# A sparse graph attention kernel: another order of the degree-sorted tiles, records loaded by another queue, second ranks computed earlier

**Trace summary.** The page is one execution under the profiler, slowest core; times in us unless marked ns, Lnnn a source line. Parts: engine busy times, 40 slices in busy tenths (PEclk is TensorE's granted clock), DMA queues, the critical chain, the costliest instruction groups (busy, mean ns, idle before and its releaser), DMA issues. The chain is left out here.

```text
span 967.3 us, 8291 instructions
## 1 busy us (share of the span) xinstructions
PE 619.0 (64%) x2112; PEld 336.9 (35%) x2112; DVE 590.7 (61%) x1575; ACT 284.8 (29%) x590; POOL 581.7 (60%) x571
## 2 busy tenths in 40 slices
PE   3888884777611334899266878794409668286763
PEld 3544442444311332555143445441204223032321
DVE  4589998899958155898437787775133444324331
ACT  4566552556300011335023425344011111101110
POOL 7888830140671477776547777714663777777772
PEclk9998896979855766999597889998659898788887
DMA  9999999899976519775537777614542666556662
GB/s 305 296 350 347 345 365 394 300 332 371 313 210 122 119 38 312 206 210 158 165 94 207 203 206 205 207 44 163 166 116 84 187 202 188 157 158 191 183 184 95
DMA packets 97381, 205.59 MB, mean 213 GB/s; under 512 B 23736, under 2 KB 25525, under 8 KB 97330
## 3 DMA queue, kind: packets, MB, share of 16 engines
q0 software_dynamic: 39008, 110.48, 39.2%
q1 hardware_dynamic: 53714, 85.89, 26.6%
q10 hardware_dynamic: 4608, 8.65, 2.5%
HBM read 183.90 MB, written 28.37 MB: 219 GB/s over the span
## 5 line engine op out<-in xcount | busy, mean ns | idle before, releaser
L1001 POOL DMA_INDIRECT arena<-table,idx_all x188 | 188.2, 1001 | 108.4 <-issue 56.0
L1373 PE MATMUL bank<-arena 128*128 128x512 f32 x312 | 164.0, 685 | 92.2 <-DMA arena<-table,idx_all 65.9
L1043 POOL DMA_INDIRECT arena<-table,idx_all x156 | 157.4, 1009 | 59.7 <-issue 43.3
L1454 DVE FIND_INDEX8 arena<-ones,arena 128x8 uint32<-128x520 f32 x256 | 177.4, 694 | 0.0
L1257 PE MATMUL bank<-arena 128*128 128x512 f32 x256 | 137.2, 685 | 32.1 <-ACT arena L1080 32.1
L1298 PE MATMUL bank<-ident,arena 128*128 128x128 f32 x752 | 94.1, 285 | 66.5 <-DVE arena L1567 66.5
L1373 PEld LDWEIGHTS bank<-arena 128*128 128x128 f32 x312 | 67.0, 222 | 189.1 <-issue 149.0
L1298 PEld LDWEIGHTS bank<-ident,arena 128*128 128x128 f32 x752 | 88.5, 148 | 86.2 <-DVE arena L1567 79.5
L961 POOL DMA_INDIRECT pair_adj<-in_adj_dram,pair_idx x80 | 102.0, 1275 | 25.4 <-issue 24.5
L1748 DVE TENSOR_TENSOR bank<-bank,x_all 128x512 f32<-128x512 f32 x32 | 22.3, 697 | 140.4 <-PE bank L1373 140.3
L1567 DVE TENSOR_TENSOR arena<-arena,bank 128x2048 f32<-128x2048 f32 (+8 forms) x32 | 105.2, 3287 | 1.1
(11 more groups left out here) (212 smaller groups left out, 831.1 us busy)
## 6 DMA issues: line engine op xcount, KB each, us to landing
arena<-in_adj_dram SPq DMA_DIRECT2D x31, 2048.0 KB, 15.7
table<-arena ACTq DMA_DIRECT2D x32, 264.0 KB
x_all<-in_x_dram SPq DMA_DIRECT2D x32, 256.0 KB, 12.4
arena<-table,idx_all POOLq DMA_INDIRECT x344, 3.7
arena<-in_adj_dram SPq DMA_DIRECT2D x2, 1024.0 KB, 6.8
score_dram<-zeros SPq DMA_DIRECT2D x8, 256.0 KB, 5.7
score_in<-score_dram SPq DMA_DIRECT2D x8, 256.0 KB, 3.4
pair_adj<-in_adj_dram,pair_idx POOLq DMA_INDIRECT x80, 6.3
```

The source lines that it names most:

```text
L1001: g.indirect_dma_start(ring[:, at + k, :], None, table0, bass.IndirectOffsetOnAxis(ap=idx_all[:, s, column:column + 1], axis=0), bounds_ch ...
L1043: g.indirect_dma_start(ring[:, RING1[s] + k, 0:D], None, table1, bass.IndirectOffsetOnAxis(ap=idx_all[:, s, k:k + 1], axis=0), bounds_chec ...
L1373: last = mm(bank[t % 4][:], edge_diag[t % 2][:, k, :], ring[:, RING1[t] + k, 0:D], start=(k == 0), stop=(k == caps(t) - 1))
L1454: found_at = v.max_index(found[u][:, g, :], ones8[:], adj_sb[b][:, g, :])
```

**Starting point.**

| | us |
|---|---|
| median of 3 runs (lowest, highest) | 969.48 (967.25, 971.74) |
| the profiled execution | 969.07 |
| its span | 967.3 |
| TensorE busy | 619.0 |
| VectorE busy | 590.7 |
| GpSimd busy | 581.7 |
| ScalarE busy | 284.8 |
| layer 0 gathers, L1001, 188 | 188.2 |
| layer 1 gathers, L1043, 156 | 157.4 |

**Computes.**

```python
h = relu(layernorm(x)); x = x + L0(h, adj)     # x 4096 x 512, f32
h = relu(layernorm(x)); x = x + L1(h)
# L0: adj 4096 x 4096, about 0.1% ones plus the diagonal, 8 heads of 64
Wh = einsum('nf,hfd->hnd', x, W)
e = leaky_relu((Wh @ a1)[:, :, None] + (Wh @ a2)[:, None, :], 0.2)
h = elu(softmax(where(adj > 0, e, -9e15)) @ Wh)
out = relu(relu(relu(enc @ W1.T + b1) @ W2.T + b2) @ W3.T + b3) @ W4.T + b4
# L1: q, k of 10000 pairs (sub, obj); att = (q * k).sum(-1) / 8
scores.at[:, sub, obj].set(att); masked by the adjacency; diagonal 1e-7
out = softmax(scores, axis=2).sum(axis=0) / 8 @ inst_feature
```

**Change tried.**

```diff
--- before.py
+++ after.py
@@ -36,8 +36,9 @@
 GT = TILES // GROUPS
 GN = GT * P
 SORTED_CAPS = (15, 8, 7, 6, 6, 5, 5, 4, 4, 4, 3, 3, 3, 2, 2, 1)
-PLACE = tuple(min(2 * s + 1, 2 * GT - 2 - 2 * s) for s in range(GT))
-CAPS = tuple(SORTED_CAPS[PLACE.index(i)] for i in range(GT))
+PLACE = (tuple(max(GT - 1 - 2 * s, 2 * s - GT) for s in range(GT)),
+         tuple((min(2 * s + 1, 2 * GT - 2 - 2 * s) + GT // 2) % GT for s in range(GT)))
+CAPS = tuple(SORTED_CAPS[PLACE[g].index(i)] for g in range(GROUPS) for i in range(GT))
 NCLASS = SLOTS + 1
 RECW = SLOTS + 1
 NATW = SLOTS + 2
@@ -55,7 +56,7 @@
 
 
 def caps(s):
-    return CAPS[s % GT]
+    return CAPS[s]
 
 
 def loads(s):
@@ -895,8 +896,6 @@
                 if t == 2:
                     sp.wait_ge(dummy_made, 3)
                     sp.dma_start(table0_rows[TILES], dummy).then_inc(dummy_stored, 16)
-                if t == 26:
-                    load_records(0)
             sp.wait_ge(rank_ready, GROUPS)
             sp.dma_start(w1_sb, w1t.rearrange("(k p) n -> p k n", p=P)).then_inc(weights2_in, 16)
             sp.dma_start(w2_sb, w2t.rearrange("(k p) n -> p k n", p=P)).then_inc(weights2_in, 16)
@@ -1132,6 +1131,9 @@
                 turn_copy(t)
                 if t >= 1:
                     copy_table(t - 1)
+                if t == 26:
+                    act.wait_ge(rec_stored[0], 16 * GT)
+                    act.dma_start(rec[:, 0:GT, :], rec_groups[0]).then_inc(rec_in, 16)
             copy_table(TILES - 1)
 
             def probabilities(t):
@@ -1511,9 +1513,12 @@
                 seq(v.tensor_scalar(rank_lo, rank_i, P - 1, None, ALU.bitwise_and))
                 link(v.tensor_scalar(rank_hi, rank_i, 7, None, ALU.logical_shift_right))
 
-                link(v.tensor_scalar(place_end, rank_hi, -2.0, float(2 * GT - 2), ALU.mult, ALU.add))
-                link(v.tensor_scalar(place, rank_hi, 2.0, 1.0, ALU.mult, ALU.add))
-                link(v.tensor_tensor(place, place, place_end, ALU.min))
+                link(v.tensor_scalar(place_end, rank_hi, -2.0, float((GT - 1, 2 * GT - 2)[n]), ALU.mult, ALU.add))
+                link(v.tensor_scalar(place, rank_hi, 2.0, float((-GT, 1)[n]), ALU.mult, ALU.add))
+                link(v.tensor_tensor(place, place, place_end, (ALU.max, ALU.min)[n]))
+                if n == 1:
+                    link(v.tensor_scalar(place_end, place, GT / 2, float(-GT), ALU.is_ge, ALU.mult))
+                    link(v.scalar_tensor_tensor(out=place, in0=place, scalar=GT / 2, in1=place_end, op0=ALU.add, op1=ALU.add))
                 position = node[:, group(n), SLOTS + 1]
                 link(v.scalar_tensor_tensor(out=position, in0=rank_lo, scalar=float(GT), in1=place,
                                             op0=ALU.mult, op1=ALU.add))
@@ -1538,7 +1543,7 @@
                     degrees(0)
                 if t == 19:
                     ranks(0)
-                if t == 27:
+                if t == 25:
                     indices(0)
             for k in range(SEG - 1):
                 neighbours(TILES - 1, k)
@@ -1672,6 +1677,8 @@
             for i in range(TILES + 18):
                 if i < TILES:
                     scale(i)
+                if i == 0:
+                    ranks(1)
                 if i + 1 < TILES:
                     exponents(i + 1)
                 if 1 <= i <= TILES:
@@ -1680,8 +1687,6 @@
                     add_to_x(i - 10)
                 if i >= 14 and (i - 14) % QUAD == 0 and (i - 14) // QUAD < QUADS:
                     norm((i - 14) // QUAD)
-                if i == 0:
-                    ranks(1)
                 if i == 3:
                     hits_count()
                 if i == 5:
```

**Predicted.** Layer 0 after the scan was taken as bound by GpSimd, about 1.3 us per gather, with ring-slot waits at full length on the path. Sum: 969.5 + 12 - 1.4 - 2 = 978 us, range 959 to 989 us.

**Outcome.** The kernel now needs 2.6% more time.

The changed kernel takes 993.04 us, median of 4 runs (992.32 to 994.96), against 968.37 us before (965.92 to 971.74): ratio 1.0255, 95% interval 1.0219 to 1.0292. It is slower by 24.7 us. The work is the same: the busy times of the engines differ by less than 1% (TensorE's weight loads, which overlap its matmuls, by 1.6%), but the span grew from 967.3 to 990.5 us.

The account below looks back on a forecast made before the run.

Parts of the forecast that it names:

- The direction and the mechanism of layer 0: Layer 0 after the scan: GpSimd's gathers set the pace, changed waits for ring slots count at full length; slower, chance 0.57.
- The gain at the start: Layer 0, tile 3: its wait for the slots of tile 1 goes, gain 28.5 us; ring starts at most 1.4 us sooner.
- The waits of layer 0: Layer 0 ring waits in 26 slots: 64 us in the new order against 51.6 before, 12 us more.
- Layer 1: Layer 1: 11.7 us wait behind tile 1 goes, tile 15 waits about 6 us; together about -2 us.
- The step: Layer 1 part of the forecast: fewer gathers before the first output, last tile six slots instead of four; about -2 us together.
- The way to the other side: Layer 0: small tiles come through in 8 to 10 us, not 16, waits nearly vanish; 958 us; faster 0.27.

Follow-up runs that it names:

- the three moves: Kernel before, old tile order, with record load on ScalarE's queue, indices after tile 25 and ranks ahead of tile 1's exponents: 960.28 us, ratio 0.9895.

**Why the prediction was wrong.**

The main cause of the 24.7 us is the new order of the tiles in a ring of 26 slots. It makes GpSimd, which issues one gather each 1.3 us and sets the pace, wait 70.2 us for ring slots in layer 0, where it waited 51.6 us before, and it adds 6.1 us of waits in layer 1. With the order alone changed the kernel took 996.25 us; with the old order and all the rest of the change 960.28 us; and with the whole change and one slot more, so that the sixteen-slot tile fits behind its predecessor, 955.64 us, while the same slot gave the kernel before nothing (968.35 us).

- **The direction and the mechanism of layer 0 were right.** The forecast said slower, because the layout in 26 slots sends four tiles back onto slots that are still in use. The trace shows those four waits there and no other long one.
- **The gain at the start came whole.** The wait of 28.5 us at tile 3, for slots of the sixteen-slot tile 1, was forecast to go, and it went. The ring was to start at most 1.4 us sooner; it started 2.7 us sooner. GpSimd then waited 12.8 us for the table, so that the x gathers, 14.7 us earlier, brought little more.
- **The waits of layer 0 were mis-sized.** The forecast was 64 us in all, 12 more than before; measured were 70.2 us, 18.6 more than 51.6. The waits at tiles 17, 25 and 27 were right within 0.8 us (18.7, 8.3 and 16.8 against 18.3, 9 and 17). The wait at tile 15 was put at 15.5 us, from the some 16 us that a common tile takes from its last gather until its slots are free, and was 19.9 us: the two-slot tile that it waits for was issued right behind one of nine slots and had to stand behind its scaling, its sum and the MLP of other tiles. For the narrow pairs the forecast had three small waits, 4 us together; there were four (at tiles 9, 11, 13 and 14), 6.6 us together.
- **Layer 1 had the wrong sign, and this is the largest error.** The step said that layer 1 gains 2 us, since the wait behind its fifteen-slot tile goes. It became 6.2 us longer. The wait of 11.7 us did go, but the waits for the first output took back 7.9 us of it (12.5 and 1.8 us where 6.4 stood), so that at the beginning 18.1 us of waits became 14.3. The first output needs the scores of the pairs, a softmax over four tiles, and now a sum over four slots instead of one. It was ready for GpSimd 39.9 us after the layer's start, against 44.3 us before, but the new order has 17 gathers ahead of that point instead of 26, which is 11.7 us less of issuing. The forecast named the fewer gathers, yet its own terms (-11.7, +6 and -2 in all) leave only 3.7 us for them and the wider last tile together. The fifteen-slot tile later waits 8.2 us where 6 was forecast, and the other waits add 1.6 us.
- **The sum.** Forecast 12 - 1.4 - 2 = 8.6 us slower. Measured in the two profiled spans: 18.6 us of ring waits in layer 0, -2.7 us at the ring's start, 2.2 us more between the last gather of layer 0 and layer 1 (64.9 against 62.7 us), which the forecast did not have, 6.2 us in layer 1, and -1.1 us in what is left, 23.2 us in all. The waits of both layers were sized too low, and so the range, which ended at 989 us, didn't hold 993.
- **The way to the other side was not there.** The forecast's other case, 958 us, would have needed small tiles that come through in 8 to 10 us when little is queued before them. The two-slot tile took 19.9 us after its last gather. The tiles behind the four small waits at 347 to 390 us took 16.5 to 17.9 us; these waits cost only 1.3 to 2.2 us each because ten to twelve gathers lay between.

**What to carry to other kernels.**

With a producer at a fixed pace and a ring, lay the new sizes into the ring by hand before anything else, and count for each item how many issues lie between it and the last owner of its slots; what is missing from the time of that owner through the pipeline is the wait. Don't take that time from the owner's own size alone, but look at what stands just before it: here a two-slot tile right behind one of nine slots took 19.9 us, where a five-slot tile in a common place took 16.5. And look for sums that miss the ring by one slot: a tile of 16 slots behind slot 11 didn't fit into 26, and with 27 slots the waits of layer 0 fell from 70.2 to 42.4 us and the kernel by 37 us.

Moving a wide item from the front to the middle doesn't remove its drain. At the front the sixteen-slot tile finds the ring empty and costs only the wait behind it (28.5 us here); in the middle it cost two, 19.9 us to get its slots and 18.7 us behind it. More slots were worth more than any order: the old order with the three moves took 960.28 us in 26 slots and 923.89 us in 31.

**What the runs showed of the hardware.**

- GpSimd's pace was the same in all eight traces: a median of 1.00 us for an indirect gather of 128 rows of 2112 bytes and 0.30 us before the next. The spans less GpSimd's waits agree within 6.5 us, though the granted TensorE clock in the stretch from 480 to 640 us was 0.90 of full speed before and 0.84 after, a mix of the levels 1.2 and 2.4 GHz in both, with TensorE busy for 122.2 and 107.1 of the 160 us. In the longest new wait, 391 to 412 us, it was 1.00 (2.4 GHz). No run shows that the clock cost time by itself.
- Such a gather lands a median of 3.8 us after its issue (3.4 at the least) and up to 7.5 us in the kernel after. The Trainium skill, DMA: Bandwidth & Descriptors, section on the anatomy of one DMA on GpSimd's path, fits 2.0 us plus the bytes over 436e3, an estimate of 2.6 us for these 270,336 bytes, and says that most of the fixed part is completion. The measured median is 1.2 us longer than this estimate, and it decides.
- Ranks that are ready sooner release the queue that waits for them. With the moves alone the weight loads started at 284.4 instead of 302.3 us, on top of the last gathers of the widest tile (364 GB/s against 198 from 288 to 292 us), and that tile's data could be used 6.6 us after the last issue instead of 2.7. That the loads caused this delay is the likely reading of the two traces; no run had one without the other.
